# Load order of the constants, place of the weight expansion, conv product by halves, and a shared root in a 1-core transformer and MoE kernel

## The diff under test

Four edits. The five constant loads are issued after the second quarter of the input and not after the first. The expansion of the conv weights comes after both halves of the norms. The second convolution's first half waits for four Gelus of its batch row and its second half for all eight, where the whole product waited for eight. The last two chunks of the final norm take one root together.

```diff
             for q in range(4):
                 sp.dma_start(x_tm[:, q * n:(q + 1) * n, :], x_v[:, q * n:(q + 1) * n, :]).then_inc(x_in[q], 16)
-                if q == 0:
+                if q == 1:
                     sp.dma_start(cst[:, :], a["consts"]).then_inc(const_in, 16)
...
                     if t % CT == CT - 1:
                         ins.then_inc(xn_ready, 1)
                 dve.drain()
-                if p == 0:
-                    conv_weights()
+            conv_weights()
...
-            for j in range(XCHUNKS // 2, XCHUNKS):
+            for j in range(XCHUNKS // 2, XCHUNKS - 2):
                 add_routed(j)
                 ffn_stats(j, 0)
                 scale_of(CT, EPS_LN, rstd2)
                 ffn_norm(j, 0)
+            for j in range(XCHUNKS - 2, XCHUNKS):
+                add_routed(j)
+                ffn_stats(j, j % 2 * CT)
+            scale_of(2 * CT, EPS_LN, rstd2)
+            ffn_norm(XCHUNKS - 2, 0)
+            ffn_norm(XCHUNKS - 1, CT)
...
             def conv2(b):
 
-                pe.wait_ge(c1_done, CG * (b + 1))
                 for hf in range(2):
+                    pe.wait_ge(c1_done, CG * b + (hf + 1) * CG // 2)
                     if b:
                         pe.wait_ge(c2_done, 2 * b - 1 + hf)
```

## The computation

```python
x = L0_attn_x                      # (4, 1024, 128) float32
xn = _layernorm(x, axis=-1)
x = x + attn(xn, ...) + moe(xn, ...)

# attn: convolutions over the sequence, then 4 layers of linear attention, then an FFN
h = gelu(conv1d_grouped(x.T, conv1_w, conv1_b, c))     # 128 -> 512 channels, 5 taps
h = conv1d_grouped(h, conv2_w, conv2_b, c)             # 512 -> 128 channels, 5 taps
h = layernorm(h.T + x, ln0_g, ln0_b)
for i in range(4):
    h = linear_attention(h, Wq[i], bq[i], Wk[i], bk[i], Wv[i], bv[i], lnA_g[i], lnA_b[i])
f = gelu(h @ W1 + b1) @ W2 + b2
return layernorm(f + h, ln2_g, ln2_b)

# moe: a shared expert and the best 6 of 64 experts, from the best 4 of 8 groups
shared = silu(x @ sg_w.T) * (x @ su_w.T) @ sd_w.T
scores = sigmoid(x @ gate_w.T) + gate_bias
...
return shared + routed
```

## Baseline

| | before |
|---|---|
| median of 3 runs | 715.39 us (714.61 to 715.62) |
| the profiled execution, its own time | 714.32 us |
| its span in the profile | 712.5 us |
| TensorE busy | 641.9 us, 90% |
| VectorE busy | 512.9 us, 72% |
| GpSimd busy | 458.7 us, 64% |
| ScalarE busy | 370.1 us, 52% |
| chain that ended last | TensorE 76%, VectorE 12%, ScalarE 6%, issue 2%, DMA 1% |

### Its profile

How to read it: one execution, slowest core, us unless ns; L and a number is a source line. 1 busy time by engine, 2 the same in 40 slices (tenths; PEclk the granted TensorE clock), 3 DMA queues, 4 the chain that set the end, 5 groups by cost and what they waited for, 6 DMA issues and landing times.

```text
span 712.5 us, 15670 instructions
## 1 busy us (share of the span) xinstructions
PE 641.9 (90%) x4568; PEld 514.0 (72%) x4569; DVE 512.9 (72%) x1774; ACT 370.1 (52%) x766; POOL 458.7 (64%) x417
## 2 busy tenths in 40 slices
PE   0799888969999699999999999799999999989992
PEld 0753443347777599999999998577777777757772
DVE  5998579964787566666666766377878787875886
ACT  0654346435565465555555555265666655568430
POOL 1040578775777777776278888888877787777000
PEclk9999999989999899999999999899999999999997
DMA  8999999679112388887889997332221122122111
GB/s 284 224 129 381 175 297 398 238 272 372 46 50 57 104 267 264 265 270 217 269 268 243 254 248 193 46 38 35 35 49 49 49 42 51 47 53 38 31 45 45
DMA packets 64744, 114.68 MB, mean 161 GB/s; under 512 B 10674, under 2 KB 34612, under 8 KB 61748
## 3 DMA queue, kind: packets, MB, share of 16 engines
q1 hardware_dynamic: 41652, 88.76, 41.1%
q0 software_dynamic: 23040, 25.29, 16.5%
HBM read 55.02 MB, written 58.98 MB: 160 GB/s over the span
## 4 chain that ended last, share of the span: by engine, by line
PE 76%; DVE 12%; ACT 6%; issue 2%; DVEq 2%; DMA 1%; SPq 0%; ACTq 0%
PE bank L1569 10%; PE bank L1550 10%; PE bank L1410 8%; PE bank L1395 5%; PE bank L1542 5%; PE bank L1240 5%; PE bank L1464 5%; PE bank L1465 4%; PE bank L1302 3%; PE bank L1474 3%; PE bank L1558 2%; PE bank L1274 2%; PE bank L1486 2%; PE bank L1450 2%; ACT u L1103 2%
## 5 line engine op out<-in xcount | busy, mean ns | idle before, releaser
L501 POOL DMA_INDIRECT rows_in<-xn_r,addr x192 | 193.9, 1010 | 55.3 <-issue 54.5
L509 POOL DMA_INDIRECT xn_r<-rows_out,addr x128 | 181.5, 1418 | 55.1 <-issue 38.7
L1550 PE MATMUL bank<-arena,u 128*128 x640 | 84.7, 275 | 0.3 <-ACT u L1197 0.3
L1569 PE MATMUL bank<-arena,u 128*128 x640 | 84.6, 275 | 0.0
L509 POOL DMA_INDIRECT arena<-rows_out,addr x64 | 65.8, 1029 | 19.5 <-issue 19.5
L1550 PEld LDWEIGHTS bank<-arena,u 128*128 128x128 f32 x640 | 77.8, 192 | 0.6 <-issue 0.6
L1197 ACT ACTIVATE u<-bank 128x512 f32<-128x512 f32 x80 | 47.6, 597 | 58.8 <-PE bank L1542 58.1
L1569 PEld LDWEIGHTS bank<-arena,u 128*128 128x128 f32 x640 | 77.8, 192 | 0.3 <-issue 0.2
L909 DVE TENSOR_TENSOR u<-u,bank 128x256 f32<-128x256 f32 x80 | 33.7, 421 | 57.7 <-ACT u L1205 56.1
L1410 PE MATMUL bank<-u 128*128 128x130 f32 x512 | 66.0, 291 | 8.8 <-DVE u L831 8.8
L1410 PEld LDWEIGHTS bank<-u 128*128 128x128 f32 x512 | 64.4, 207 | 9.3 <-DVE u L831 9.3
(11 more groups left out here) (182 smaller groups left out, 1250.3 us busy)
## 6 DMA issues: line engine op xcount, KB each, us to landing
rows_in<-arena SPq DMA_DIRECT2D x20, 1032.0 KB, 24.3
u<-rows_in SPq DMA_DIRECT2D x80, 258.0 KB
rows_out<-u SPq DMA_DIRECT2D x80, 256.0 KB
arena<-in_wgu SPq DMA_DIRECT2D x1, 4096.0 KB
arena<-in_wed SPq DMA_DIRECT2D x1, 4096.0 KB
arena<-x_pairs SPq DMA_DIRECT2D x16, 255.5 KB, 14.0
rows_in<-xn_r,addr POOLq DMA_INDIRECT x192, 6.5
x_tm<-in_x SPq DMA_DIRECT2D x4, 512.0 KB, 6.1
```

The source lines that it names most:

```text
L501: pool.indirect_dma_start(xs[p][:, :], bass.IndirectOffsetOnAxis(addr[:, q:q + 1].bitcast(U32), 0), xn_w[:, t, :], None).then_inc(scattere ...
L509: pool.indirect_dma_start(dst, None, ys[p][:, :], bass.IndirectOffsetOnAxis(addr[:, q:q + 1].bitcast(U32), 0), compute_op=ALU.add if add e ...
L1550: ins = pe.matmul(bank[2 + b][:, t * P:(t + 1) * P], xT[b][:, t * P:(t + 1) * P], wgu_sb[:, bass.ds(expert(r, t), 1), :].rearrange("p a v ...
L1569: ins = pe.matmul(bank[6 + b][:, t * P:(t + 1) * P], hT[b][:, t * P:(t + 1) * P], wed_sb[:, bass.ds(expert(r, t), 1), :].rearrange("p a v ...
```

## Timing with the edit

New time over old: 1.0036, so close to no change.

| | before | changed |
|---|---|---|
| median, 20 runs each | 715.45 us (712.97 to 720.54) | 718.91 us (713.22 to 724.18) |
| ratio to before, 95% interval | | 1.0036, 1.0019 to 1.0052 |
| profiled execution, own time | 714.32 us | 721.43 us |
| its span | 712.5 us | 719.6 us |

The change made the kernel slower by 0.36%, some 3.5 us. The two profiled executions stand 7.1 us apart: the one of after is one of its slower ones, so their differences show the mechanism, and the medians its size.

A forecast was written before the change was run, and what follows sets the result against it. VectorE was taken to bound the first 34 us, TensorE most of the chain afterwards, both almost level in the tail. Terms 2.0 - 1.0 + 2.6 + 0.2 = 3.8 us gained gave 711.6 us, range 707.6 to 713.8.

The forecast's parts named there:

- The quarter's earlier arrival: Start: with no constant loads ahead, the second input quarter arrives by about 6.5 us, so the first norms gain about 2.8 us.
- the shorter way to the second norms: Start: the weight expansion leaves the stretch before the second norms, gaining another 2.5 us; norms end near 28.9, not 34.1.
- The hold in the bias add: Start: GpSimd's bias add holds the expansion's final cast until about 39; convolution starts near 39.3, 2 us gained.
- The forecast's way out: Start: if the expansion's final cast is not held by GpSimd's bias add, up to 3.5 us more is gained.
- Routing 2 us late: After the norms: routing starts 5 us later, escapes the 3.2 us hold, and is net 2 us late.
- TensorE's 1 us of waiting for its scan: Routing's scan, 0.22 us from TensorE's count before, now costs TensorE about 1 us of waiting.
- the strongest way to a slower kernel: Held cast delays routing; later scatter and count wait lengthen every following stage, 717 us; chance of slower 0.03.
- The product by halves: Second convolution: four products each lose a 0.78 us wait, 3.1 us, of which perhaps 0.5 is hidden by routing.
- The shared root: Tail: saves VectorE 2.9 us, but the last product ends at 700.0, so the end gains only 0.2 us.

## Looking back

### Why the prediction was wrong

The cause of the slowdown: the weight expansion, moved behind the norms, fell under GpSimd's bias add and was held in it for 9.2 us; with that, routing ended 1.95 us later, GpSimd's row of 192 scatters, which brings the experts their rows, started and ended later, and TensorE, which had come to the second half of the experts a little earlier than before, stood 4.1 us without rows in the profiled execution and then ran 5.3 us at half clock. With the expansion put back alone the kernel took 713.06 us, with the bias add left out 714.46 us, and with the last 16 scatters left out 711.78 us, against 718.91 us for the change; the same 16 left out of the kernel before gained nothing clear of the noise (713.59 against 714.7 us). The move done alone on the kernel before gave 718.30 us against 715.28, with the same hold of 9.21 us and scatters 4.7 us later, but its profiled execution had no wait at the experts. The forecast was 711.6 us.

- **The quarter's earlier arrival and the shorter way to the second norms**, forecast at 2.8 and 2.5 us: right. The norms ended at 28.9 us as forecast, 34.1 before.
- **The hold in the bias add**: rightly foreseen, for the wrong instruction. Forecast was the final cast; held was the second of four products, 9.21 us, and two products and the cast still came behind it. The convolution began at 40.12 us, 1.2 us earlier instead of 2.0. The Trainium skill, page "SBUF — State Buffer", section "Who interferes with whom", has it so: a VectorE instruction with two SBUF inputs contends with a GpSimd instruction that reads SBUF, the ports that the two engines share are an exclusive lock, and the order of issue decides who blocks. The trace agrees: the product begun 0.06 us ahead of the add took 0.69 us, the next one 9.21 us until the add's end, and with the add left out 0.55 us. The forecast's way out, up to 3.5 us more if nothing is held, wasn't there: with the add left out the convolution waited for its input from memory and began at 40.57 us.
- **Routing 2 us late and TensorE's 1 us of waiting for its scan**: right; 1.95 us, and a wait of 1.02 us.
- **The step that failed**: the forecast put the price of late routing at that 1 us and let the rest end there. The scatters start from the end of routing, and nothing in the sum followed them. Before, the rows of the experts' second half lay ready only some 0.7 us (an estimate from the load's issue and its 3 us of landing) ahead of TensorE's need, so all that TensorE gained in front was worth at most that. In the changed kernel their load came 3.7 us later, 1.95 of it from routing and 1.8 from within the row of scatters, and became a wait of 4.1 us and 3.0 us of low clock. The forecast did name delayed scatters as the strongest way to a slower kernel, with 717 us, but gave slower a chance of only 0.03. The chain that ended last was no warning: it holds no scatter before the change, and it doesn't show how close behind it another chain runs.
- **The product by halves**, forecast at 3.1 us less 0.5: the waits of 0.78 us ahead of the four products are gone, as forecast, but the trace can't show them as time, since TensorE's earliness was lost at the second half of the experts. What all four edits gain together shows in the two kernels without the last 16 scatters, 711.78 us changed against 713.59 before; no run parts it by edit.
- **The shared root**, forecast at 0.2 us because the last product ends too late for it: right. From the last product to the end took 9.82 us before (699.99 to 709.81) and 9.64 now (707.29 to 716.93). The changed kernel's timeline of the tail shows VectorE waiting for TensorE:

```profile
706.90 0.39 PE L1492 MATMUL bank<-cst,arena 128*128 128x128 f32 x2
707.33 0.89 DVE L969 BATCH_NORM_STATS2 stats<-bank 128x6 f32<-128x128 f32 x4 [2.94 <-PE bank L1492]
...
715.79 1.14 DVE L979 SCALAR_TENSOR_TENSOR x_tm<-arena,rstd_r,x_tm 128x128 f32<-128x128 f32 x4
```

What stays open: how much of the loss is the wait and how much the clock in a typical execution, and why the row of scatters took 1.8 us longer in the changed kernel's profiled execution; it varied between 257.0 and 259.8 us over the profiled executions that kept all scatters. Single executions differ by several microseconds in when TensorE reaches the experts (239.95 to 251.61 us over the profiled executions), and a delay of 1.8 us put ahead of the scatters of the kernel before moved its median by nothing that could be measured (715.32 against 715.28 us; the interval of the ratio, 0.9975 to 1.0050, doesn't exclude a loss of the change's size). So the lateness of the scatters costs where TensorE is early, and the change made both: scatters later, TensorE earlier. TensorE's own time varied too: ten convolution matmuls of the third batch row took 4.9 us in five of the eight profiled executions and 5.8 to 7.3 us at a lower granted clock in three, one of these the kernel before without its last 16 scatters.

### What to carry to other kernels

Before work is moved on one engine, list all that starts from its end, also what is needed only 250 us later, and read how long ahead of its use each of these chains ends; a long row of equal instructions on another engine with 0.7 us to spare is as good as critical. VectorE work that is moved into the time of a large GpSimd instruction can be held until that one ends, as the weight expansion was here; look for two-input VectorE instructions in it, not only for single-input ones. A gain in front of a fixed date is no gain: it makes the wait longer, and here a TensorE that waited 2.07 us or more paid again in clock.

### What the runs showed of the hardware

- A GpSimd add of 128 x 4,096 (9.3 to 9.9 us) held VectorE's two-input product of 128 x 384 (9.21 us, 0.55 without the add) and, in the kernel before, a one-input tensor-scalar of 128 x 128 (3.21 us, 0.23 outside the add), each until the add ended; a one-input reduce of 128 x 1,024, begun within the add in the kernel before, ran in 1.22 us.
- After a TensorE idle of 4.11 us the granted clock was 0.50, the 1.2 GHz level, for the next 5.3 us of nearly full work. After a wait of 2.07 us, in the kernel without the bias add, it was 0.63 over the next 4.6 us, and eight matmuls took 2.07 us and not 1.06; after 0.84 us of waiting, in the kernel with the expansion put back, the same eight matmuls took 1.15 us and not 2.07.
